# Cross attentions of a Perceiver kernel: scores of two units together, six score banks, one shared sum bank and one shared preparation bank

## The chip, the core and the metric

The kernel runs on one core of one Trainium2 chip. Its time is device microseconds of one launch. Engines are named as the profile names them: PE (TensorE, matrix products), DVE (VectorE), ACT (ScalarE), POOL (GpSimd) and SP (SyncE, which here only issues transfers). PSUM, into which PE writes, has eight banks of 128 x 512 float32.

## What is computed

Two layers of a model on `x` (4 batches, 128 rows, 128 features). Each layer adds, each after a layer norm: a cross attention to a context of 2048 rows per batch, a second attention and a feed-forward. The change touches the cross attentions alone. That of layer 0, called masked here:

```python
q, k, v = split_heads(x @ wq + bq), split_heads(ctx @ wk + bk), split_heads(ctx @ wv + bv)   # 16 heads of 8
logits = einsum('bhqd,bhkd->bhqk', q, k) / sqrt(8) + (1 - mask) * -1e9
attn = softmax(logits) * group_prob        # group_prob: 4 x 128 x 2048, the "sides" below
out = merge_heads(einsum('bhqk,bhkd->bhqd', attn, v)) @ wo + bo
```

That of layer 1, called unmasked, has no mask, no `group_prob` and no `wo`, `bo`. Everything is float32 with 128 queries, 2048 keys and 16 heads per batch.

## The kernel before, in words

`cross_attention(layer, w, masked)` (line 507) is one block in which each engine runs its own hand-written program; semaphores join them. There is no scheduler: the order in the code is the order on the engine.

**Preparation.** The context of a batch comes in four groups of 512 rows (g = 0 to 3). For each group PE turns the rows (`turn`, L705), ACT copies them (`xa_ctxT`, L890), PE forms keys (L721) and values (L727), ACT copies the keys as float16 (L895), DVE forms their float16 residual (L1019) and maximum (L1022), DVE stores the values (L1028), and in the masked layer PE turns the `group_prob` sides (L735) and ACT copies them (`xa_gpT`, L901). Keys and residuals go to a scratch in device memory (L614) and come back as a stack in two halves (`xa_kstack`, eight transfers per half, L629). Before the first batch this runs alone. For batch b + 1 it runs inside batch b, one step at a time.

**Units.** A batch is 32 units: 16 chunks of 128 keys, each in two halves of eight heads. A unit is four score products (`score`, L759), one exponential on ACT (L930, 128 x 1024), in the masked layer four denominator products of the exponentials with a column of ones (L774) and a DVE product with the sides (`weigh`, L1048), then eight value products (L782). `mix` is the denominators and values of one unit. Exponentials and weighed products lie in rings of four buffers.

**Banks before.** Scores use banks 0 to 3, two per unit; numerators 4, denominators 5 (masked); keys, sides and rows of the next group use 6; values 7. PE issues `score(u + 2)`, then `mix(u)`, then after units 2, 5 and 7 of each eight a step of preparation: keys; values and sides; rows. At a batch's end ACT copies numerators and denominators (L966, L967), masked, or DVE the numerators (L1148), PE clears the accumulator with a product of zeros (L855), and DVE inverts denominators on all 512 columns (L1073, in four parts; L1196 for the last batch). Unmasked, a product spreads the denominators first (L866). After the loop a closing block multiplies with `wo`, padded to 32 rows per head (L1185), or with an identity in the same form in the unmasked layer.

**Transfers.** All are issued by SP in program order: one buffer of context rows (L636), one of sides (L663), and the mask check's rows, 2 x (1024 + 960) KB at m = 5 and at m = 9, compared on DVE (L991). The masks of two batches must be in for the first comparison of each pair; the comparisons stand in the last eight units of batches 0 and 1.

## Time and profile before

| | |
|---|---|
| median of 3 runs | 791.57 us (782.91 to 792.14) |
| profiled execution | 791.7 us, span 790.0 us |
| PE busy | 629.4 us, 80% |
| ACT busy | 395.6 us, 50% |
| DVE busy | 382.5 us, 48% |
| POOL busy | 14.3 us, 2% |
| mean granted PE clock | 0.896 |
| moved by transfers | 62.62 MB |

The span is that of one profiled execution; 1.7 us of the 791.7 lie around it. Busy shares are averages over stages with different bounds, so they are read by stretch. A busy PE is not PE at its peak: the ends of products are modelled and overlap. A granted clock of 1.00 is 2.4 GHz and 0.50 is 1.2 GHz.

### The profile page before, as it was taken

The page shows a single profiled execution, that of the slowest core. Times are in us where ns is not written, and L with a number is a line of the kernel's source. Part 1 is how long each engine was busy: PE and PEld are TensorE (multiplying, and loading weights), DVE is VectorE, ACT ScalarE, POOL GpSimd, SP SyncE. Part 2 cuts the span into 40 slices and gives each one's busy share as a digit, 9 for nine tenths or more (in the row PEclk, how much of TensorE's full clock was granted, in tenths as well). Part 3 has the DMA queues.
Part 4 walks back from the last instruction along what each step waited for, and adds up shares of the span by engine and source line. Part 5 has one row for each costly group of instructions (what it writes and reads, how often), then busy time and mean ns, then how long its engine had stood idle before and what let it go on. Part 6 is the DMA issues. An engine that isn't in the chain of part 4 may idle for free. (4 is left out here: it accounts for less than half of the span.)

```text
span 790.0 us, 18445 instructions
## 1 busy us (share of the span) xinstructions
PE 629.4 (80%) x7825; PEld 378.2 (48%) x7825; DVE 382.5 (48%) x607; ACT 395.6 (50%) x495; POOL 14.3 (2%) x34
## 2 busy tenths in 40 slices
PE   2658898898998984489759995599999979534597
PEld 1424454454554543346758664345555544313365
DVE  2338597688889995123271444312232331434144
ACT  1336576675687860153213221388988878202221
POOL 2000000000000000000000001000000000010000
PEclk9779899998999998689959996889999998956699
DMA  3299369656236000952000002755656550001300
GB/s 78 83 162 239 84 108 225 150 82 101 63 68 109 3 2 2 228 199 96 1 2 1 1 0 61 134 82 107 109 109 108 96 81 3 1 18 62 99 1 14
DMA packets 54997, 62.62 MB, mean 79 GB/s; under 512 B 10280, under 2 KB 36864, under 8 KB 53888
## 3 DMA queue, kind: packets, MB, share of 16 engines
q1 hardware_dynamic: 54912, 61.40, 37.1%
q8 instruction: 64, 1.05, 0.6%
q14 instruction: 21, 0.17, 0.1%
HBM read 50.57 MB, written 10.81 MB: 78 GB/s over the span
## 5 line engine op out<-in xcount | busy, mean ns | idle before, releaser
L1048 DVE TENSOR_TENSOR xa_g_ring<-xa_e_ring,xa_gpT 128x1024 f32<-128x1024 f32 x128 | 153.2, 1217 | 46.9 <-ACT xa_e_ring L930 28.8
L930 ACT ACTIVATE xa_e_ring<-banks,xa_neg 128x1024 f32<-128x1024 f32 x128 | 142.0, 1114 | 28.1 <-PE banks L759 26.9
L930 ACT ACTIVATE xa_e_ring<-banks 128x1024 f32<-128x1024 f32 x128 | 122.1, 1033 | 15.2 <-PE banks L759 15.1
L759 PE MATMUL banks<-xa_q_blocks,xa_kstack 64*128 64x256 f16 x1024 | 103.4, 282 | 6.9 <-DMA xa_kstack<-k_scratch 3.0
L782 PE MATMUL banks<-xa_g_ring,xa_v 128*8 128x128 f32 x2048 | 82.6, 278 | 12.3 <-DVE xa_g_ring L1048 9.5
L774 PE MATMUL banks<-xa_e_ring,ones 128*32 128x256 f32 x1024 | 83.5, 398 | 2.0 <-ACT xa_e_ring L930 2.0
L782 PE MATMUL banks<-xa_e_ring,xa_v 128*9 128x128 f32 x2048 | 82.6, 281 | 0.0
L782 PEld LDWEIGHTS banks<-xa_g_ring,xa_v 128*8 128x8 f32 x2048 | 55.5, 91 | 43.5 <-DVE xa_g_ring L1048 18.2
L759 PEld LDWEIGHTS banks<-xa_q_blocks,xa_kstack 64*128 64x128 f16 x1024 | 29.8, 95 | 76.2 <-issue 50.9
L1019 DVE SCALAR_TENSOR_TENSOR xa_k<-banks,xa_bk,xa_k 128x512 f16<-128x512 f32 x32 | 24.0, 751 | 80.9 <-ACT xa_k L895 80.7
L782 PEld LDWEIGHTS banks<-xa_e_ring,xa_v 128*9 128x9 f32 x2048 | 43.9, 91 | 28.8 <-issue 27.9
L199 PE MATMUL banks<-ident,xn 128*128 128x128 f32 x24 | 7.5, 467 | 50.0 <-DVE xn L187 50.0
L205 ACT ACTIVATE xT<-banks 128x512 f32<-128x512 f32 x6 | 3.6, 597 | 84.9 <-PE banks L199 84.9
L890 ACT ACTIVATE xa_ctxT<-banks 128x512 f32<-128x512 f32 x32 | 19.2, 600 | 49.6 <-PE banks L705 31.7
L721 PE MATMUL banks<-xa_ctxT,xa_wk 128*128 128x512 f32 x64 | 39.2, 696 | 5.1 <-ACT xa_ctxT L890 3.4
L727 PE MATMUL banks<-xa_wv,xa_ctxT 128*128 128x128 f32 x256 | 40.3, 306 | 0.0
L705 PE MATMUL banks<-ident,xa_ctx_rows 128*128 128x128 f32 x128 | 24.5, 323 | 19.2 <-DMA xa_ctx_rows<-in_ctx_dram 19.1
L727 PEld LDWEIGHTS banks<-xa_wv,xa_ctxT 128*128 128x128 f32 x256 | 35.1, 211 | 6.4 <-issue 6.4
L1028 DVE TENSOR_TENSOR xa_v<-banks,xa_bv 128x512 f32<-128x512 f32 x32 | 22.0, 688 | 28.5 <-PE banks L727 28.5
L774 PEld LDWEIGHTS banks<-xa_e_ring,ones 128*32 128x32 f32 x1024 | 20.4, 109 | 31.5 <-issue 31.5
L895 ACT ACTIVATE xa_k<-banks,xa_bk 128x512 f16<-128x512 f32 x32 | 22.0, 687 | 25.9 <-PE banks L721 25.8
L705 PEld LDWEIGHTS banks<-ident,xa_ctx_rows 128*128 128x128 f32 x128 | 16.3, 162 | 30.8 <-issue 21.3
(286 smaller groups left out, 771.0 us busy)
## 6 DMA issues: line engine op xcount, KB each, us to landing
xa_kstack<-k_scratch SPq DMA_DIRECT2D x128, 128.0 KB, 5.8
xa_ctx_rows<-in_ctx_dram SPq DMA_DIRECT2D x32, 256.0 KB, 4.1
k_scratch<-xa_k SPq DMA_DIRECT2D x32, 256.0 KB, 2.5
xa_gp<-in_fside_BxSxS_dram SPq DMA_DIRECT2D x16, 256.0 KB, 4.5
xa_mask_rows<-in_mask_BxSxS_ik_dram SPq DMA_DIRECT2D x4, 1024.0 KB
xa_next_rows<-in_mask_BxSxS_ik_dram SPq DMA_DIRECT2D x4, 896.0 KB
ret_lam_scratch<-ret_lam SPq DMA_DIRECT2D x4, 512.0 KB, 4.0
ret_lamw<-ret_lam_scratch SPq DMA_DIRECT2D x4, 512.0 KB, 5.1
```

What stands on the lines that cost most here:

```text
L705: last = nc.tensor.transpose(rows_bank(m)[:, c * P:(c + 1) * P], ctx_rows[:, c, :], ident[:])
L721: nc.tensor.matmul(bank[6][:], wk[:], ctxT[:], start=True, stop=True).then_inc(k_summed, 1)
L727: last = nc.tensor.matmul(bank[7][:, c * P:(c + 1) * P], ctxT[:, c * P:(c + 1) * P], wv[:], start=True, stop=True)
L759: last = nc.tensor.matmul(bank[2 * hf + t][:, rr * 2 * P:(rr + 1) * 2 * P], cols(kstack[rows, b % 2, 2 * hf + rr, :], c, P), q_blocks[rows ...
L774: nc.tensor.matmul(bank[5][32 * j:32 * j + 32, 2 * hf * P:(2 * hf + 2) * P], ones32[:], e_ring[:, k, :, :].rearrange("p (t r i) q -> p t r ...
L782: last = nc.tensor.matmul(bank[4][32 * j:32 * j + VW, r * P:(r + 1) * P], v[:, b % 2, c, 4 * r + j, :], pv_in[:, k, 4 * (j // 2) + 2 * rr ...
L890: nc.scalar.activation(ctxT[:], rows_bank(m), ACT.Copy).then_inc(ctxT_out, 1)
L895: nc.scalar.activation(cols(k1, g, GK), bank[6][:], ACT.Identity, bias=bk[:]).then_inc(k1_out, 1)
L930: nc.scalar.activation(e_ring[:, k, :, :].rearrange("p (r c) t -> p r (c t)", r=2), banks[:, 2 * (k % 2):2 * (k % 2) + 2, :], ACT.Exp, bia ...
L1019: nc.vector.scalar_tensor_tensor(out=cols(k2, g, GK), in0=bank[6][:], scalar=bk[:], in1=cols(k1, g, GK), op0=ALU.add, op1=ALU.subtract).th ...
L1028: nc.vector.tensor_tensor(v[:, b % 2, CPG * g:CPG * (g + 1), :, 0:DH], bank[7][:].rearrange("p (c h d) -> p c h d", c=CPG, h=H), bcast(bv[ ...
L1048: nc.vector.tensor_tensor(g_ring[:, k, :, :], e_ring[:, k, :, :], bcast(weights, 1, 8), ALU.mult).then_inc(weighted_out, 1)
```

## The change

Scores get banks 0 to 5, three pairs, and one bank, 6, holds numerators and denominators both: the column of ones becomes nine columns of which the last is one (`den_ones`), so that denominators fall into the row behind each head's eight value rows. Bank 7 alone serves all preparation from the first batch on: keys, values, sides, rows, queries, outputs and checks. PE issues `score(t + 2)` and `score(t + 3)` together at each even unit t, then mixes t and t + 1. Steps of preparation stand after single units named in tables (`AT_...`). Outputs of the batch before are now turned by PE (four transposes), inverted on 16 columns and multiplied on DVE at unit 15; the closing block keeps a small product with `wo` in the masked layer and none in the unmasked. Rows and sides have two buffers each and are loaded two or three groups ahead; the key stack's halves are issued right behind their stores; the second half is waited for at the scores of unit 16, no longer after unit 7. The mask comparisons move to units 2 and 10 of batches 1 and 2. In the unmasked layer the rows copy moves from ACT to DVE. The copy of the identity into device memory at the start is gone.

The new code, cut to its core (four levels of indentation taken off where a line has them):

```diff
+        AHEAD = 3
+        AT_KEYS, AT_VALUES, AT_SIDES, AT_ROWS = (1, 8, 19, 26), (3, 10, 21, 28), (5, 12, 23, 30), (6, 17, 24, 31)
+        AT_LIVE, AT_QUERIES, AT_OUTPUTS, AT_SPREAD = 9, 13, 15, 16
+        AT_COMPARE = (2, 10)
+        AT_BOUNDS, AT_SUMS, AT_LIMITS, AT_DECISION = 18, 22, 26, 28
...
+    def rows_bank(m):
+        return bank[m] if m < GPB else bank[7]
+
+    def keys_bank(b):
+        return bank[7] if b else bank[6]
+
+    def queries_bank(b):
+        return bank[7] if b else bank[4]
...
+            def load_rows(m):
+                if m < NGL:
+
+                    sp.wait_ge(rows_turned, G0 + m - 1)
+                    sp.dma_start(ctx_rows[:, m % 2, :, :], rows_dram[m]).then_inc(ctx_in[m % 2], 16)
+
+            def load_sides(m):
+                if masked and m < NGL:
+
+                    sp.wait_ge(sides_turned, m - 1)
+                    b, g = divmod(m, GPB)
+                    sp.dma_start(gp[:, m % 2, :], A["fside_BxSxS2_0"][b][:, g * GK:(g + 1) * GK]
+                                 ).then_inc(side_in[m % 2], 16)
+
+            load_rows(2)
+            for m in range(NGL):
+                b, g = divmod(m, GPB)
+                if g % 2:
+                    store_keys(b, g // 2)
+                load_sides(m + 2)
+                if g % 2:
+                    stack(b, g // 2)
+                load_rows(m + 3)
...
+                b, g = divmod(m - 1, GPB)
+                if m == GPB:
+
+                    pe.wait_ge(v_out, G0 + GPB)
+                if m > GPB and g == 1:
+
+                    if b >= 2:
+                        pe.wait_ge(attended, B0 + b - 1)
+                    else:
+                        pe.wait_ge(q_parts_out, 2 * (B0 + 2))
+                if m > GPB and g != 1:
 
                     if masked:
                         pe.wait_ge(gpT_out, m)
                     else:
-                        pe.wait_ge(k2_out, G0 + m)
-                pe.wait_ge(ctx_in, 16 * (G0 + m + 1))
+                        pe.wait_ge(v_out, G0 + m)
...
+                if b:
+
+                    pe.wait_ge(k2_out, n + 1)
+                elif g:
+
+                    pe.wait_ge(v_out, n)
...
+            def sides_step(b, g):
+                m = b * GPB + g
                 if masked:
-
-                    pe.wait_ge(k2_out, n + 1)
-                    pe.wait_ge(side_in, 16 * (n + 1))
+                    if b:
+
+                        pe.wait_ge(v_out, m + 1)
+                    else:
+
+                        pe.wait_ge(k2_out, m + 1)
...
+            def outputs(b):
+
+                pe.wait_ge(acc_out, B0 + b + 1)
+                if b + 2 < B:
+
+                    pe.wait_ge(q_parts_out, 2 * (B0 + b + 3))
+                elif masked:
+                    pe.wait_ge(gpT_out, NGL)
+                else:
+                    pe.wait_ge(v_out, G0 + NGL)
+                for r in range(RT):
+                    last = nc.tensor.transpose(bank[7][:, r * P:(r + 1) * P], num[:, b, r * P:(r + 1) * P],
+                                               ident[:])
+                last.then_inc(num_turned, 1)
...
+                if u >= AHEAD:
+
+                    pe.wait_ge(exp_out, n - AHEAD + 1)
                 for rr in range(2):
-                    for t in range(2):
-                        rows = slice(64 * t, 64 * t + 64)
+                    for half in range(2):
+                        rows = slice(64 * half, 64 * half + 64)
                         last = nc.tensor.matmul(
-                            bank[2 * hf + t][:, rr * 2 * P:(rr + 1) * 2 * P],
+                            bank[2 * (u % AHEAD) + half][:, rr * 2 * P:(rr + 1) * 2 * P],
...
-                            bank[5][32 * j:32 * j + 32, 2 * hf * P:(2 * hf + 2) * P], ones32[:],
-                            e_ring[:, k, :, :].rearrange("p (t r i) q -> p t r i q", t=2, r=2)[:, j // 2, :, j % 2, :],
+                            bank[6][32 * j:32 * j + DH + 1, 2 * hf * P:(2 * hf + 2) * P], den_ones[:],
...
+            for u in range(2):
+                score(u)
+            if masked:
+
+                pe.wait_ge(gpT_out, GPB)
+            else:
+                pe.wait_ge(rings_ready, 1)
+                pe.wait_ge(k2_out, G0 + GPB)
+            for b in range(B):
+                for t in range(NU):
+                    if t % 2 == 0 and b * NU + t + 2 < B * NU:
+                        score(b * NU + t + 2)
+                        score(b * NU + t + 3)
+                    if t == 0:
+                        if b:
+
+                            pe.wait_ge(acc_out, B0 + b)
+                        nc.tensor.matmul(bank[6][:], zero_bf[:], bcast(ident_bf[:], 1, 4), start=True,
+                                         stop=False, skip_group_check=True)
+                    mix(b * NU + t)
+                    if b + 1 < B:
+                        if t in AT_KEYS:
+                            keys_step(b + 1, AT_KEYS.index(t))
+                        if t in AT_VALUES:
+                            values_step(b + 1, AT_VALUES.index(t))
+                        if t in AT_SIDES:
+                            sides_step(b + 1, AT_SIDES.index(t))
+                        if t == AT_QUERIES:
+                            queries(b + 1)
+                        if t in AT_ROWS and (b + 1) * GPB + AT_ROWS.index(t) + 1 < NGL:
+                            turn((b + 1) * GPB + AT_ROWS.index(t) + 1)
+                    if b and t == AT_OUTPUTS:
+                        outputs(b - 1)
...
+                n, k, h = U0 + u, u % 4, u % AHEAD
                 act.wait_ge(scores_out, n + 1)
-
-                act.wait_ge(mixed_out, n - 3 + MIXED_AHEAD)
+                if u >= 4:
+
+                    act.wait_ge(mixed_out, n - 3)
...
+            for u in range(AHEAD):
+                exponentials(u)
+            for b in range(B):
+                for t in range(NU):
+                    if masked and b and t == 0:
+                        act.wait_ge(mixed_out, U0 + b * NU)
+                        nc.scalar.activation(num[:, b - 1, :], bank[6][:], ACT.Copy).then_inc(acc_out, 1)
+                    if b * NU + t + AHEAD < B * NU:
+                        exponentials(b * NU + t + AHEAD)
+                    if b + 1 < B:
+                        if t in AT_KEYS:
+                            keys_step(b + 1, AT_KEYS.index(t))
+                        if t in AT_SIDES:
+                            sides_step(b + 1, AT_SIDES.index(t))
...
+            def outputs(b):
+                dve.wait_ge(num_turned, B0 + b + 1)
+                by_head = bank[7].rearrange("p (h s) -> p h s", h=H)
+                nc.vector.reciprocal(rden[:], by_head[:, :, DH]).then_inc(den_inverted, 1)
+                dve.wait_ge(den_inverted, B0 + b + 1)
+                nc.vector.tensor_tensor(att_rows[:, b, :].rearrange("p (h d) -> p h d", h=H),
+                                        by_head[:, :, 0:DH], bcast(rden[:], 2, DH),
+                                        ALU.mult).then_inc(attended, 1)
```

PE in the masked layer, first batch, around the first keys step of the next batch (L759 scores, L774 denominators, L782 values, L721 keys). Before:

```order
L759 MATMUL banks<-xa_q_blocks,xa_kstack 128x256 x4
L774 MATMUL banks<-xa_e_ring,ones 32x256 x4
L782 MATMUL banks<-xa_g_ring,xa_v 8x128 x8
L721 MATMUL banks<-xa_ctxT,xa_wk 128x512
L759 MATMUL banks<-xa_q_blocks,xa_kstack 128x256 x4
L774 MATMUL banks<-xa_e_ring,ones 32x256 x4
L782 MATMUL banks<-xa_g_ring,xa_v 8x128 x8
L759 MATMUL banks<-xa_q_blocks,xa_kstack 128x256 x4
L774 MATMUL banks<-xa_e_ring,ones 32x256 x4
```

With the change (L784 scores, L799 denominators, L808 values, L709 keys, L721 values of the context):

```order
L808 MATMUL banks<-xa_g_ring,xa_v 8x128 x8
L799 MATMUL banks<-xa_e_ring,den_ones 9x256 x4
L808 MATMUL banks<-xa_g_ring,xa_v 8x128 x8
L709 MATMUL banks<-xa_ctxT,xa_wk 128x512
L784 MATMUL banks<-xa_q_blocks,xa_kstack 128x256 x8
L799 MATMUL banks<-xa_e_ring,den_ones 9x256 x4
L808 MATMUL banks<-xa_g_ring,xa_v 8x128 x8
L799 MATMUL banks<-xa_e_ring,den_ones 9x256 x4
L808 MATMUL banks<-xa_g_ring,xa_v 8x128 x8
L721 MATMUL banks<-xa_wv,xa_ctxT 128x128 x4
L784 MATMUL banks<-xa_q_blocks,xa_kstack 128x256 x8
L799 MATMUL banks<-xa_e_ring,den_ones 9x256 x4
```

The score products now come eight at a time, the denominators and values of two units follow each other, and the keys product stands after the second mix of a pair, ahead of the scores that follow; the value products stand two units behind it.

DVE in the masked layer around the first mask comparison (L1048 weighed products, L1019 and L1022 key residual and maximum, L1028 value copy, L1038 query residuals, L991 comparison). Before, in the last eight units of batch 0:

```order
L1028 TENSOR_TENSOR xa_v<-banks,xa_bv 128x512
L1048 TENSOR_TENSOR xa_g_ring<-xa_e_ring,xa_gpT 128x1024 x2
L1038 TENSOR_TENSOR xa_q_parts<-banks,xa_q_parts 32x512 x2
L1048 TENSOR_TENSOR xa_g_ring<-xa_e_ring,xa_gpT 128x1024 x2
L991 ISA xa_mask_rows,xa_unlike<-xa_mask_rows,xa_next_rows 128x2048
L991 ISA xa_unlike 128x1
L1048 TENSOR_TENSOR xa_g_ring<-xa_e_ring,xa_gpT 128x1024
L1019 SCALAR_TENSOR_TENSOR xa_k<-banks,xa_bk,xa_k 128x512
L1022 TENSOR_REDUCE xa_kmax<-xa_k 128x1
L1048 TENSOR_TENSOR xa_g_ring<-xa_e_ring,xa_gpT 128x1024 x3
```

With the change, at the start of batch 1 (L1074 weighed products, L1031 and L1034 residual and maximum, L1042 value copy, L992 comparison):

```order
L1074 TENSOR_TENSOR xa_g_ring<-xa_e_ring,xa_gpT 128x1024 x2
L1042 TENSOR_TENSOR xa_v<-banks,xa_bv 128x512
L1074 TENSOR_TENSOR xa_g_ring<-xa_e_ring,xa_gpT 128x1024 x5
L1031 SCALAR_TENSOR_TENSOR xa_k<-banks,xa_bk,xa_k 128x512
L1034 TENSOR_REDUCE xa_kmax<-xa_k 128x1
L1074 TENSOR_TENSOR xa_g_ring<-xa_e_ring,xa_gpT 128x1024
L992 ISA xa_mask_rows,xa_unlike<-xa_mask_rows,xa_next_rows 128x2048
L992 ISA xa_unlike 128x1
L1074 TENSOR_TENSOR xa_g_ring<-xa_e_ring,xa_gpT 128x1024
L1042 TENSOR_TENSOR xa_v<-banks,xa_bv 128x512
L1074 TENSOR_TENSOR xa_g_ring<-xa_e_ring,xa_gpT 128x1024 x5
L1031 SCALAR_TENSOR_TENSOR xa_k<-banks,xa_bk,xa_k 128x512
```

The comparison stands two units into batch 1, between the keys step and the value copy of the next batch.

## Rows read from the trace of the kernel before

**Rows 1.** Busy time by stretch: stretch and length, engines with instruction counts, clock, DMA

```profile
14.75:53.10 38.35, 22.51 (x98) 15.29 (x98) 11.67 (x22) 9.98 (x17) 0.00 (x0) 0.77 0.52 118
53.10:122.40 69.30, 61.21 (x976) 32.55 (x975) 52.55 (x51) 46.26 (x51) 0.00 (x0) 0.93 0.72 145
122.40:190.95 68.55, 60.33 (x974) 32.71 (x975) 55.40 (x57) 44.58 (x49) 0.00 (x0) 0.95 0.66 139
190.95:251.35 60.40, 56.50 (x971) 30.82 (x971) 51.68 (x55) 43.88 (x48) 0.00 (x0) 1.00 0.46 84
251.35:299.90 48.55, 45.15 (x899) 22.88 (x899) 44.15 (x51) 34.00 (x31) 0.00 (x0) 1.00 0.09 11
299.90:309.60 9.70, 5.70 (x32) 5.35 (x32) 6.62 (x10) 0.00 (x0) 0.00 (x0) 0.82 0.00 0
482.00:512.80 30.80, 18.78 (x80) 13.31 (x80) 11.21 (x18) 7.89 (x14) 1.47 (x2) 0.72 0.58 116
512.80:557.20 44.40, 42.55 (x703) 22.30 (x701) 10.24 (x16) 39.03 (x46) 0.00 (x0) 0.92 0.56 102
557.20:640.70 83.50, 81.19 (x1403) 43.72 (x1403) 29.17 (x36) 73.17 (x87) 0.00 (x0) 1.00 0.56 97
640.70:678.60 37.90, 33.20 (x644) 15.87 (x644) 6.72 (x12) 28.84 (x31) 0.00 (x0) 0.91 0.23 30
678.60:691.70 13.10, 5.88 (x38) 4.76 (x34) 6.13 (x9) 0.00 (x0) 0.00 (x0) 0.84 0.00 0
178.00:186.00 8.00, 6.33 (x58) 3.77 (x60) 7.97 (x10) 1.69 (x2) 0.00 (x0) 0.57 0.19 68
```

**Rows 2.** Timeline, one masked unit: start, length, engine, line, operation

```profile
271.84 0.39 PE L759 MATMUL banks<-xa_q_blocks,xa_kstack 64*128 64x256 f16 x4
272.16 0.16 PEld L774 LDWEIGHTS banks<-xa_e_ring,ones 128*32 128x32 f32 x8 [0.21 <-issue]
272.27 1.12 ACT L930 ACTIVATE xa_e_ring<-banks,xa_neg 128x1024 f32<-128x1024 f32 x1 [0.22 <-PE banks L759]
272.61 0.62 PE L782 MATMUL banks<-xa_g_ring,xa_v 128*8 128x128 f32 x16
273.17 0.39 PE L759 MATMUL banks<-xa_q_blocks,xa_kstack 64*128 64x256 f16 x4
```

**Rows 3.** Timeline of PE, the first scores of the masked layer

```profile
52.14 1.03 PE L759 MATMUL banks<-xa_q_blocks,xa_kstack 64*128 64x256 f16 x8
...
54.07 0.60 PE L759 MATMUL banks<-xa_q_blocks,xa_kstack 64*128 64x256 f16 x4
```

**Rows 4.** Timeline of ACT, eight unmasked exponentials

```profile
641.44 7.44 ACT L930 ACTIVATE xa_e_ring<-banks 128x1024 f32<-128x1024 f32 x8 [0.76 <-PE banks L759]
```

**Rows 5.** Groups by line: count, busy us, mean ns of one, idle before

```profile
L1048 DVE TENSOR_TENSOR xa_g_ring<-xa_e_ring,xa_gpT 128x1024 f32<-128x1024 f32 x128 | 153.2, 1217 | 46.9 <-ACT xa_e_ring L930 28.8 <-issue 14.9
...
L1019 DVE SCALAR_TENSOR_TENSOR xa_k<-banks,xa_bk,xa_k 128x512 f16<-128x512 f32 x32 | 24.0, 751 | 80.9 <-ACT xa_k L895 80.7
...
L991 DVE CUSTOM_DVE_ANT_0 xa_mask_rows<-xa_mask_rows,xa_next_rows 128x2048 int32<-128x2048 int32 x4 | 9.1, 2283 | 0.0
...
L1196 DVE RECIPROCAL xa_den<-banks 128x512 f32<-128x512 f32 x2 | 6.7, 3354 | 3.3 <-PE banks L1181 3.3
```

**Rows 6.** PE's waits (total, times, longest) and timeline rows of SP and PE

```profile
PE banks L705 <- DMA xa_ctx_rows<-in_ctx_dram: 19.1, 7, 6.6
...
PE banks L735 <- DMA xa_gp<-in_fside_BxSxS_dram: 5.4, 2, 2.9
...
499.12 3.60 SPq L629 DMA_DIRECT2D xa_kstack<-k_scratch  x8
...
510.82 1.09 PE L705 MATMUL banks<-ident,xa_ctx_rows 128*128 128x128 f32 x4 [4.78 <-DMA xa_ctx_rows<-in_ctx_dram]
```

**Rows 7.** Timeline of PE, a batch boundary and a spread product

```profile
122.40 0.61 PE L855 MATMUL banks<-ident_bf,zero_bf 128*128 128x512 bf16 x2 [1.67 <-ACT xa_den L967]
...
586.76 1.02 PE L866 MATMUL banks<-xa_num,spread_den 128*128 128x512 f32 x2
```

524 lines of the change are left out of this document (220 added, 304 removed).

## Prediction

> **What bounds the kernel now.** I read the table of busy time by stretch first [rows 1], because the change touches only the two cross attentions. Their rows (all but the last) add up to 505 of the 790.0 us: 295 masked, 210 unmasked. The retention, the band attention and both feed-forwards keep their code. In every batch row PE is busy 88 to 97% of the time; DVE comes next in the masked layer and ACT in the unmasked one. So PE's order decides inside a batch. The preparation rows differ: PE is busy 22.5 of 38.35 us and 18.8 of 30.8.
>
> The timeline of one masked unit shows PE with no gap: scores 0.32 us, denominators 0.45, values 0.56, sum 1.33 [rows 2]. An unmasked unit has no denominators: 1.33 - 0.45 = 0.88. Beside it ACT takes 7.44 / 8 = 0.93 us for each unmasked exponential [rows 4]. There ACT is already slower than PE per unit and catches up only during PE's preparation steps.
>
> **Term 1, pairs.** At half clock eight score products take 1.03 us and four take 0.60 [rows 3]: a second group adds 0.43, which is 0.21 at full clock, while its slot is 0.32. So 0.11 of each slot is the passage to the next kind of product. Values and denominators stream the same number of float32 columns on the same four column tiles, yet the slots are 0.56 and 0.45 [rows 2]: another 0.11, paid when scores follow. The pair pays each once instead of twice: 0.22 per pair, 3.5 us in 16 pairs; scores are 0.53, two masked mixes 1.91. In batches 0 to 2 eight of the 16 preparation steps stand between the two mixes of a pair and give back 0.11 each: 2.6 us remain. Bounds: 0, if the passage is paid anyway, to 3.5.
>
> **Term 2, new waits.** Keys, values, sides and the rows of the next chunk now share bank 7. Each step must find its predecessor read out, and most stand only two units apart. Where the first stands after an odd unit (1, 3, 5 and 19, 21, 23), PE issues the next pair's scores only after it, but ACT and DVE do that pair's first exponential and product before their part of the step. Values after keys at unit 1: from the start of the scores, 0.43 to the exponential, 1.12 for it [rows 2], 1.22 for DVE's product, 0.75 for the key residual [rows 5] = 3.5. PE fills 2.44 until then. It stands 1.0 us. Sides after values: the same path ends in the value copy, taken like the residual: 1.0 again. Rows after sides at unit 6: 0.43 + 1.12 + 0.6 for the sides' copy = 2.1 against 0.53 + 0.9: 0.65. Two such groups and 0.3 at each of the other two: 5.9 us in masked batches 0 to 2 each. Unmasked, values after keys: 0.43 + 0.93 + 0.7 for the key copy + 0.75 = 2.8 against 0.53 + 1.0: 1.3 twice, with the others 3.1 us.
> The outputs of the batch before (unit 15, batches 1 and 2) wait for DVE's two query residuals of unit 13, behind unit 16: 0.43 + 1.12 + 1.22 + 1.4 = 4.1 against 2.4, 1.7 us; the rows at unit 17 then wait 0.9 for DVE's part of the outputs. Together 2.6, unmasked 1.8.
> The mask comparisons, 2.28 us each on DVE [rows 5], move to units 2 and 10 of batches 1 and 2. Unit 6's product and the value copy queue behind the first, and PE's sides wait for that copy: 1.4 more, the second 0.4: 1.8. Before, they and the reciprocals stood in the last eight units of a batch.
> At a boundary ACT must do unit 2's exponential and a rows copy before it copies the accumulator: PE waits about 2.0 us (1.5 where no rows follow); the old wait is 1.67 [rows 7].
> These prices are sums of durations on one path. Lower bound 0, where ACT and DVE run further ahead than I think; upper bound double, if DVE falls a whole step behind.
>
> **Term 3, transfers.** Rows and sides are loaded two ahead. Before, PE waited 19.1 us for context rows and 5.4 for sides [rows 6]; 13.2 of both stands in the masked preparation. More loads now stand ahead of PE's first product, the output weights and biases among those it waits for: +1.1. That would clear the first accumulator at 53.10 - 13.2 + 1.1 = 41.0. But chunk 4's rows queue behind the first half of the key stack. Unmasked, that stack is issued from 499.12 and the rows behind it reach PE at 510.82 [rows 6], 11.7 later. Now it follows the second chunk's keys, half of the way from 15.8 to 41 plus 3 for the store, about 32: rows at 43.7, cleared at 44.8 against 53.10, **-8.3** (bounds -12 and -2). In the unmasked layer nothing ahead of those 499.12 changes: **-1.5**.
> The masks now leave at about unit 17 of batches 0 and 1 instead of at the start. They are 3.8 MB each time, 20 us at 145 / 0.72 = 200 GB/s of a full DMA share [rows 1]; the 15 units and steps to their use last about 28. Hidden; up to 5 us if not.
> The second key half is needed at unit 16 and no longer after unit 7, so it no longer stops PE in the last unmasked batch, nor does the lower clock after that stop follow.
>
> **Term 4, ends.** A reciprocal of the whole accumulator is 3.35 us [rows 5]; now 16 columns are inverted after four transposes. Masked tail, 9.70 with DVE busy 6.62 [rows 1]: out go 3.35, a product of 0.7 and 2.3 of the 3.1 in which DVE waits; in come about 2.6 of transposes, copies and a small product: **-3.7**. Unmasked, 13.10: out go 3.35, 0.7 and PE's products, 5.9; in come 1.4: **-8.6**.
>
> **The sum, by rows 1.** PE's own work in a masked batch is its busy time in batch 2, at full clock: 56.5, less 2.6 is 53.9. Batch 0: 53.9 + 5.9 + 2.0 = 61.8 against 69.30, **-7.5**; its old half-clock stretch and side wait vanish. Batch 1: 53.9 + 0.5 for the output transposes + 5.9 + 2.6 + 1.8 + 2.0 + 1 for gaps of no clear cause = 67.7 against 68.55, **-0.8**. Batch 2, which had no masks and few waits: 53.9 + 0.5 + 5.9 + 2.6 + 1.8 + 1.5 = 66.2 against 60.40, **+5.8**. Batch 3: 45.15 - 3.5 + 0.5 + 1.5 behind the range check = 43.7 against 48.55, **-4.9**. Unmasked batch 0: 44.40 - 2.6 + 3.1 + 0.8 = 45.7, **+1.3**. Batches 1 and 2: 81.19 less two spread products of 0.9 [rows 7] and 5.2, plus 1.0, 6.2, 3.6 and boundaries of 1.4 = 86.4 against 83.50, **+2.9**. Batch 3 is bounded by ACT: 32 x 0.93 + 1.7 = 31.5 against 37.90, **-6.4**. With -8.3, -1.5, -3.7 and -8.6: **-31.7**. The profiled execution took 791.7 us, as the median 791.57 did: **760 us**.
>
> **The clock.** With PE waiting before and in it, the stretch of 178 to 186 ran at 0.57 of the full clock; but masked batch 3 kept 1.00 although PE idles 3.4 of its 48.55 us in short waits [rows 1]. My waits are like the latter, so the sum takes none of it. The Trainium skill, "TensorE: Matmul & The Clock Gate", section "A second HAM failure mode: psum-queue depth-cycling", says the opposite: a kernel that cycles through PSUM banks idles in small pieces often enough that the clock swings between its two levels. By it the time would be that of the first rival.
>
> **Rivals.**
> (a) Slower than before: the waits of term 2 bring the clock to its lower level in each of the 12 odd groups and after the four output waits. Some 6 us there do what 3 would do: 16 x 3 = 48, 808 us. It decides from about 11 such stretches. For: three waits within 10 us of a group. Against: batch 3. 0.07.
> (b) No new waits, since the engines run ahead: 26.5 masked and 12.9 unmasked less, 721 us; half of them, 740. Against: in program order nothing lets DVE pass. 0.12.
> (c) The loads gain little: stack or masks land late, preparation -2, masks +5: 771. 0.13.
> (d) The change doesn't speed up the units, since each group of products pays its passage: 22.6 more (six batches at 2.6, two at 3.5), 783 us. Against: rows 3. 0.10.
> Forecast: 0.58.
>
> **Numbers.** 2% of 791.6 is 15.8, about what a measurement tells from no change: faster is below 775.8. Faster: the forecast, (b), most of (c): 0.80. Same: (d) and parts of (a) and (c): 0.15. Slower, over 807.4: the worse half of (a): 0.05. The range reaches down to (b) with half the waits and up past (d), 738 to 784; outside are full (b) and (a).
>
> **What would show it.** Score products in groups of eight, at 0.53 us; a masked pair in 2.44, an unmasked one between 1.54 and 1.86; waits of about 1 us before the value and side products at units 3, 5, 21, 23, released by the key residual and the value copy; masked batch 2 longer than before; the first accumulator cleared at 44.8; a last unmasked batch near 31. I am wrong if those waits are missing, if PE's clock dips inside batches 1 and 2, or if DVE waits for the masks.

## The result, and the profile after

The changed kernel takes **767.48 us** (median of 4 runs, 765.51 to 769.03) against 788.12 for the kernel before (4 runs beside it, 782.91 to 792.14): ratio 0.973, 95% interval 0.969 to 0.977. The forecast was 760 us in a range of 738 to 784. Against the profiled execution before, whose span was 790.0 us, the span is 766.6: 23.4 us gained where 31.7 were forecast.

The same table by stretch as [rows 1], of the changed kernel (same columns; a batch again runs from one clearing of the accumulator to the next):

```profile
15.93:46.84 30.91, 20.21 (x106) 14.11 (x107) 11.96 (x23) 11.32 (x18) 0.00 (x0) 0.90 0.70 149
46.84:111.38 64.54, 56.10 (x976) 32.91 (x974) 49.95 (x50) 43.92 (x51) 0.00 (x0) 0.97 0.73 152
111.38:179.81 68.43, 58.40 (x978) 34.17 (x978) 51.95 (x54) 42.54 (x49) 0.00 (x0) 0.95 0.63 141
179.81:248.24 68.43, 58.92 (x974) 34.16 (x974) 51.46 (x54) 42.17 (x48) 0.00 (x0) 0.93 0.35 66
248.24:290.59 42.35, 40.74 (x894) 24.60 (x894) 38.67 (x47) 31.14 (x30) 0.00 (x0) 1.00 0.12 15
290.59:298.40 7.81, 3.46 (x17) 2.56 (x16) 3.22 (x10) 0.77 (x2) 0.00 (x0) 0.66 0.00 0
474.19:503.13 28.94, 15.77 (x88) 11.05 (x88) 13.77 (x22) 7.58 (x10) 0.00 (x0) 0.79 0.59 117
503.13:545.72 42.59, 38.54 (x704) 24.17 (x702) 13.22 (x20) 35.84 (x42) 0.00 (x0) 0.98 0.62 105
545.72:632.91 87.19, 76.82 (x1406) 48.96 (x1407) 26.93 (x43) 68.42 (x79) 0.00 (x0) 0.98 0.53 90
632.91:662.34 29.43, 27.58 (x638) 17.28 (x638) 3.92 (x16) 28.22 (x31) 0.00 (x0) 1.00 0.28 36
662.34:666.17 3.83, 0.66 (x4) 0.42 (x4) 1.93 (x4) 0.00 (x0) 0.00 (x0) 0.88 0.00 0
```

Read it beside [rows 1] in two columns. The length: masked batch 2 grew from 60.40 to 68.43, masked batch 3 fell from 48.55 to 42.35, unmasked batch 3 from 37.90 to 29.43. And length less PE's busy time, which is PE's idle time: 3.9 us in masked batch 2 before, 9.5 now. The kernel before gave PE more to do and kept it busy; the changed one gives it less and lets it stand. That its busy time in masked batch 2 is still the longer one, 58.92 against 56.50, is the clock: without dips the same products take 54.51 (kernel e4 below). The clock column holds what the forecast had left out: 0.93 in masked batch 2, where it was 1.00.

What PE waited for in masked batches 0 to 2 and then in unmasked 0 to 2 (total us, times, longest us):

```profile
PE banks L736 <- DVE xa_v L1042: 8.1, 6, 2.1
PE banks L721 <- DVE xa_k L1031: 6.5, 6, 1.2
PE banks L857 <- ACT xa_num L968: 5.4, 3, 2.0
PE banks L765 <- DVE xa_q_parts L1052: 4.1, 2, 2.0
PE banks L697 <- ACT xa_gpT L916: 2.5, 5, 0.5
...
PE banks L721 <- DVE xa_k L1031: 8.3, 6, 1.6
PE banks L765 <- DVE xa_q_parts L1052: 3.9, 2, 1.9
PE banks L857 <- ACT xa_e_ring L943: 1.7, 2, 0.8
```

These are the waits of term 2 by name: values (L721) behind the key residual, sides (L736) behind the value copy, outputs (L765) behind the query residuals, the clearing (L857) behind the accumulator's copy. Together 40.5 us. One of them, the sides after unit 5 of masked batch 1, on the three engines:

```profile
119.77 1.16 PE L721 MATMUL banks<-xa_wv,xa_ctxT 128*128 128x128 f32 x8 [1.06 <-DVE xa_k L1031]
120.86 0.61 PE L784 MATMUL banks<-xa_q_blocks,xa_kstack 64*128 64x256 f16 x8
...
125.44 0.66 PE L736 MATMUL banks<-ident,xa_gp 128*128 128x128 f32 x4 [1.82 <-DVE xa_v L1042]
...
121.30 2.12 ACT L943 ACTIVATE xa_e_ring<-banks,xa_neg 128x1024 f32<-128x1024 f32 x2 [1.92 <-PE banks L784]
...
121.36 2.28 DVE L992 CUSTOM_DVE_ANT_0 xa_mask_rows<-xa_mask_rows,xa_next_rows 128x2048 int32<-128x2048 int32 x1
123.57 1.22 DVE L1074 TENSOR_TENSOR xa_g_ring<-xa_e_ring,xa_gpT 128x1024 f32<-128x1024 f32 x1
124.70 0.68 DVE L1042 TENSOR_TENSOR xa_v<-banks,xa_bv 128x512 f32<-128x512 f32 x1
```

PE has the values' sums ready when the next scores start, at 120.86. DVE could copy them then, but its next instructions are the comparison and unit 6's product. The latter also needs an exponential of scores that PE issued only after the values. The copy ends at 125.4, and the sides wait for it.

### The profile page after: what moved, and what is told of

Its sections match the earlier page's. It is cut to its first block and busy times, and to the rows that moved or that the text cites. A ratio compares the mean times of both kernels' runs of the same rounds, so it can differ in the third digit from the quotient of the medians.

```text
span 766.6 us, 18346 instructions
## 1 busy us (share of the span) xinstructions
PE 596.1 (78%) x7793; PEld 384.7 (50%) x7793; DVE 363.9 (47%) x615; ACT 380.0 (50%) x478; POOL 12.8 (2%) x30
## 5 line engine op out<-in xcount | busy, mean ns | idle before, releaser
L1074 DVE TENSOR_TENSOR xa_g_ring<-xa_e_ring,xa_gpT 128x1024 f32<-128x1024 f32 x128 | 153.2, 1221 | 60.0 <-ACT xa_e_ring L943 49.0
L943 ACT ACTIVATE xa_e_ring<-banks,xa_neg 128x1024 f32<-128x1024 f32 x128 | 137.9, 1114 | 80.8 <-PE banks L784 80.8
L808 PE MATMUL banks<-xa_g_ring,xa_v 128*8 128x128 f32 x2048 | 84.5, 283 | 2.9 <-DVE xa_g_ring L1074 2.7
L799 PE MATMUL banks<-xa_e_ring,den_ones 128*9 128x256 f32 x1024 | 83.6, 396 | 0.0
L784 PE MATMUL banks<-xa_q_blocks,xa_kstack 64*128 64x256 f16 x1024 | 81.5, 279 | 2.1 <-ACT xa_e_ring L943 2.1
L808 PEld LDWEIGHTS banks<-xa_g_ring,xa_v 128*8 128x8 f32 x2048 | 57.6, 93 | 35.3 <-DVE xa_g_ring L1074 6.6
L808 PE MATMUL banks<-xa_e_ring,xa_v 128*9 128x128 f32 x2048 | 74.6, 277 | 0.8 <-ACT xa_e_ring L943 0.6
L784 PEld LDWEIGHTS banks<-xa_q_blocks,xa_kstack 64*128 64x128 f16 x1024 | 40.2, 96 | 39.7 <-issue 26.2
L808 PEld LDWEIGHTS banks<-xa_e_ring,xa_v 128*9 128x9 f32 x2048 | 47.7, 91 | 24.0 <-issue 22.1
L1031 DVE SCALAR_TENSOR_TENSOR xa_k<-banks,xa_bk,xa_k 128x512 f16<-128x512 f32 x32 | 23.9, 748 | 55.9 <-ACT xa_k L907 55.7
L721 PE MATMUL banks<-xa_wv,xa_ctxT 128*128 128x128 f32 x256 | 36.8, 288 | 14.8 <-DVE xa_k L1031 14.8
L709 PE MATMUL banks<-xa_ctxT,xa_wk 128*128 128x512 f32 x64 | 37.6, 670 | 8.4 <-DVE xa_ctxT L1023 5.6
L721 PEld LDWEIGHTS banks<-xa_wv,xa_ctxT 128*128 128x128 f32 x256 | 31.8, 195 | 21.8 <-DVE xa_k L1031 19.5
L799 PEld LDWEIGHTS banks<-xa_e_ring,den_ones 128*9 128x9 f32 x1024 | 20.0, 91 | 22.5 <-issue 21.3
L187 PEld LDWEIGHTS banks<-ident,xn 128*128 128x128 f32 x24 | 4.3, 179 | 52.9 <-DVE xn L175 51.5
L1023 DVE COPY xa_ctxT<-banks 128x512 f32<-128x512 f32 x16 | 11.0, 689 | 30.8 <-PE banks L697 30.8
```

Source lines behind the costliest of these rows:

```text
L709: nc.tensor.matmul(keys_bank(b)[:], wk[:], ctxT[:], start=True, stop=True).then_inc(k_summed, 1)
L721: last = nc.tensor.matmul(bank[7][:, c * P:(c + 1) * P], ctxT[:, c * P:(c + 1) * P], wv[:], start=True, stop=True)
L784: last = nc.tensor.matmul(bank[2 * (u % AHEAD) + half][:, rr * 2 * P:(rr + 1) * 2 * P], cols(kstack[rows, b % 2, 2 * hf + rr, :], c, P), q ...
L799: nc.tensor.matmul(bank[6][32 * j:32 * j + DH + 1, 2 * hf * P:(2 * hf + 2) * P], den_ones[:], e_ring[:, k, :, :].rearrange("p (t r i) q -> ...
L808: last = nc.tensor.matmul(bank[6][32 * j:32 * j + VW, r * P:(r + 1) * P], v[:, b % 2, c, 4 * r + j, :], pv_in[:, k, 4 * (j // 2) + 2 * rr ...
L943: nc.scalar.activation(e_ring[:, k, :, :].rearrange("p (r c) t -> p r (c t)", r=2), banks[:, 2 * h:2 * h + 2, :], ACT.Exp, bias=cols(neg, ...
```

## The experiments

The cause named by the forecast is an order: at an odd unit t PE issues the step first and the scores of unit t+3 after it, while ACT and DVE have unit t+3's exponential and product first and their part of the step after them. The rival is that bank 7 can't be read out faster. The other questions are what a pair is worth, what bounds the preparation, what the comparisons cost, and what brings the clock down. The kernels ran in four groups on different chips, each beside the kernel before, whose medians there were 788.12 (the changed kernel), 788.35 (e1 to e4), 789.24 (f2 to f4, g1) and 790.05 us (f4 once more, h1, h2). A difference of one or two microseconds between kernels of different groups says nothing.

**Steps first at odd units (e1).** On ACT, and in the same way on DVE with `weigh` (and `outputs` ahead of it):

```diff
-    if b * NU + t + AHEAD < B * NU:
+    if t % 2 == 0 and b * NU + t + AHEAD < B * NU:
         exponentials(b * NU + t + AHEAD)
     ...  (keys, sides, queries, spread, rows)
+    if t % 2 and b * NU + t + AHEAD < B * NU:
+        exponentials(b * NU + t + AHEAD)
```

> The changed kernel with one difference: after an odd unit, ScalarE and VectorE take their part of that unit's step (copy, residual, value copy, outputs) ahead of unit t+3's exponential and weighed product, which can't start before PE has finished the step anyway. Nothing is added or left out. Theory A (the waits of term 2 come from that order, and they also bring the clock down after the outputs' wait): the waits of 1.0 to 1.3 us ahead of values and sides at units 3, 5, 21 and 23, of 0.5 ahead of rows at 6 and 24, and of 2.0 ahead of the outputs disappear; in the changed kernel's trace PE waits 14.8 + 8.1 + 2.5 + 8.0 = 33 us in them, of which some is in the preparation. About 28 us less than the changed kernel, some 740 us. Rival B (bank 7 cannot be read out faster: the copies themselves fill the time, so the wait only changes its releaser): within 5 us of the changed kernel.

Measured: 735.58 us (734.09 to 735.8), ratio to the kernel before 0.932, 0.927 to 0.936; 32 us less than the changed kernel. Its waits in masked batches 0 to 2, and its three masked batches by stretch:

```profile
PE banks L857 <- ACT xa_num L968: 4.8, 3, 1.6
PE banks L736 <- DVE xa_v L1044: 3.0, 2, 1.5
...
PE banks L765 <- DVE xa_q_parts L1054: 1.8, 2, 0.9
```

```profile
47.60:106.55 58.95, 56.51 (x976) 33.18 (x974) 48.87 (x50) 43.88 (x51) 0.00 (x0) 0.96 0.78 163
106.55:167.60 61.05, 55.13 (x978) 33.11 (x978) 51.36 (x54) 42.41 (x49) 0.00 (x0) 1.00 0.76 161
167.60:227.01 59.41, 55.52 (x974) 33.12 (x974) 51.36 (x54) 41.93 (x48) 0.00 (x0) 0.97 0.41 78
```

The waits for keys and rows are gone from the list, the sides wait only twice, behind the comparison. No copy became faster (a value copy takes 686 ns in both kernels), so the rival falls: the order was the cause. Masked batch 2 is 9.0 us shorter, 3.4 of which is PE busy time, that is clock, and 5.6 idle time. Theory A expected 28 us and got 32. Over the eight batches of both layers PE's idle time fell by 23.6 us and its busy time by 7.6, so the waits alone gave less than expected and the clock the rest.

**Scores of one unit at a time (e2)**, against e1:

```diff
-    if t % 2 == 0 and b * NU + t + 2 < B * NU:
-        score(b * NU + t + 2)
-        score(b * NU + t + 3)
+    if b * NU + t + 2 < B * NU:
+        score(b * NU + t + 2)
```

> To be read against the kernel with the steps first (e1). Scores of one unit at a time again: unit t+2's scores ahead of every unit t, and therefore steps ahead of exponential and product at every unit. Banks, tables and everything else as in the changed kernel. Theory A (each change of kind of product costs 0.11 us, term 1): a masked pair 2.62 instead of 2.40 and an unmasked one 1.76 instead of 1.54 where no step stands between; 22.6 us more than e1. Rival (a group of score products costs the same alone, or the passage is covered): the same time as e1 within 4 us.

Measured: 749.00 us (747.33 to 752.76), ratio 0.951, 0.945 to 0.956: 13.4 us above e1. The last masked batch, which has no steps, in e2 and then in e1, and two units in e2's timeline:

```profile
227.06:273.01 45.95, 43.93 (x898) 22.38 (x898) 39.79 (x47) 32.67 (x30) 0.00 (x0) 1.00 0.08 11
```

```profile
227.01:269.01 42.00, 40.73 (x894) 24.58 (x894) 38.78 (x47) 31.10 (x30) 0.00 (x0) 1.00 0.12 15
```

```profile
262.56 0.39 PE L784 MATMUL banks<-xa_q_blocks,xa_kstack 64*128 64x256 f16 x4
262.88 0.62 PE L799 MATMUL banks<-xa_e_ring,den_ones 128*9 128x256 f32 x8
263.32 0.62 PE L808 MATMUL banks<-xa_g_ring,xa_v 128*8 128x128 f32 x16
263.87 0.39 PE L784 MATMUL banks<-xa_q_blocks,xa_kstack 64*128 64x256 f16 x4
```

A unit takes 1.31, two 2.62, where a pair takes 2.40 in the changed kernel (its score products start at 262.41 and next at 264.81 us): 0.22 per pair as term 1 said. The batch loses 3.95 us. But the whole is 13.4 and not 22.6. The masked batches with steps lost only 1.0, 1.4 and 0.7, since e1 still had 2.4 to 5.9 us of PE idle time in each into which the added work fell, and the last unmasked batch 1.8 of 3.5 (31.23 against 29.43), since ACT bounds it. And pairing costs 1.0 at the start of a layer: the scores of unit 3 must be issued with those of unit 2 and wait for the first exponential. The singles clear the accumulator 2.4 us after chunk 4's rows are taken up, the changed kernel 3.4. Chunk 4's rows also came 2.1 us earlier in e2's profiled execution (42.10 against 44.16 us), which the edit does not touch.

**Rows ahead of the stack (e3).** `load_rows(4)` issued ahead of `stack(0, 0)`.

> The changed kernel with chunk 4's context rows issued ahead of the first half of the first key stack instead of behind it, in both layers. In the changed kernel PE waits 6.6 and 7.3 us for these rows. Theory A (the stack itself takes the DMA engines until then, so the scores wait for it in place of the rows): the wait moves from the transposes of chunk 4 to the scores, and about 1 us is gained in each layer, 2 in all, too little to tell. Rival (the order of the queue is the loss): about 6 in each layer, 12 less, 755 us.

Measured: 763.66 us (762.78 to 766.61), ratio 0.968, 0.963 to 0.972, an interval that overlaps the changed kernel's. The wait moved, as theory A said. Chunk 4's transposes wait 0.53 us and the first scores stand:

```profile
45.89 1.46 PE L787 MATMUL banks<-xa_q_blocks,xa_kstack 64*128 64x256 f16 x12 [7.18 <-issue]
```

The profile names no releaser; the only thing that these products wait for and that isn't long done is the stack. That is an inference, not a record of the trace. The accumulator was cleared 1.5 us later in the masked layer; counted from the end of masked batch 3 it was cleared 2.6 us earlier in the unmasked one.

**Without the comparisons (e4).** The check of equal mask rows is left out.

```diff
-    nc.vector.tensor_tensor_reduce(mask_rows..., ALU.subtract, ALU.max, unlike[:, b:b + 1])
+    nc.vector.memset(unlike[:, b:b + 1], 0.0)
```

> The changed kernel without the four mask comparisons on VectorE (2.28 us each); the masks are loaded as before, and a memset of a column stands in the comparison's place, so the check of equal mask rows is left out. Theory A (term 2: a comparison delays the value copy behind it, 1.4 us at unit 2 and 0.4 at unit 10, and nothing else): 3.6 us less than the changed kernel, 764 us, and masked batches 1 and 2 about 66.6 instead of 68.4. Rival B (the comparisons hold VectorE back so that the clock dips in batches 1 and 2 come from them): 8 us less or more. Rival C (hidden): no difference.

Measured: 758.14 us (756.86 to 761.13), ratio 0.962, 0.957 to 0.967: 9.3 us less, so rival B by its number. But masked batch 0, in which no comparison stands, is 1.15 us shorter too (63.39), and both kernels meet the same wait at the boundary behind it, 1.97 us for the accumulator's copy. The changed kernel, four microseconds each before and behind 112.00:

```profile
108.00:112.00 4.00, 2.03 (x33) 1.02 (x25) 2.33 (x2) 2.92 (x5) 0.00 (x0) 1.00 0.84 152
112.00:116.00 4.00, 4.00 (x50) 2.04 (x42) 1.23 (x1) 0.33 (x1) 0.00 (x0) 0.57 1.06 121
```

and the same two stretches of the program in e4, where they lie 0.96 us earlier:

```profile
107.04:111.04 4.00, 2.03 (x33) 1.02 (x25) 2.34 (x2) 2.92 (x5) 0.00 (x0) 1.00 0.81 151
111.04:115.04 4.00, 4.00 (x82) 2.26 (x78) 1.23 (x1) 1.28 (x2) 0.00 (x0) 1.00 1.07 123
```

The first lines are the same to 0.01 us of PE's busy time, and so are PE's eight waits of 0.4 us and more from the start of masked batch 0 to the boundary behind it, each 0.95 or 0.96 us earlier in e4. Behind them the clock is at its lower level in one and at its upper in the other, 50 products against 82. So not all of the 9.3 is the comparisons' doing. Masked batches 1 and 2 are 2.7 and 4.7 us shorter (65.69 and 63.78) at a clock of 1.00, and PE's busy time in them fell by 3.4 and 4.4, which is the clock alone; the idle time hardly changed. The sides waited 2.7 us in them instead of 6.0, but the rows 4.0 instead of 1.7, and a pause of 1.5 that names no releaser appeared. What the comparisons cost apart from the clock stays open here.

**Shifted (g1).** Three more zero products ahead of the first clearing of each layer.

> The changed kernel with three more zero products ahead of the clearing of the first accumulator in each of the two layers (0.54 us each at half clock, 1.6 together): the batches that follow keep their code and their waits and only begin 1.6 us later. Theory A (whether a wait of about 2 us brings the clock down depends on the moment at which it falls, since two kernels with the same waits around the boundary between masked batches 0 and 1 had the clock at 0.5 and at 1.00 behind it): single batches differ from the changed kernel's by 1 us or more in either direction, and their granted clock with them; the total lies anywhere between 764 and 774. Rival B (the same waits bring the same clock): every batch within 0.3 us of the changed kernel's, the total 770.7.

Measured: 765.55 us (762.79 to 771.07), ratio 0.973, 0.966 to 0.980: no difference in the total. Its masked batches 1 and 2 by stretch:

```profile
109.85:176.65 66.80, 56.84 (x978) 33.36 (x978) 51.96 (x54) 42.52 (x49) 0.00 (x0) 0.97 0.66 144
176.65:244.46 67.81, 57.45 (x974) 33.72 (x974) 51.47 (x54) 42.12 (x48) 0.00 (x0) 0.95 0.38 67
```

The same code as in the changed kernel, 1.6 and 0.6 us shorter, the third unmasked batch by 1.4 with its clock at 1.00 instead of 0.96. The second unmasked batch is the same to the hundredth, 43.47. Rival B (same waits, same clock) falls. The shift was not the 1.6 us that was meant: the rows of chunk 4 came 1.1 us earlier in this execution, so batch 0 began only 0.14 us later than the changed kernel's. It was 1.7 us shorter, but not by the shift: the added products ran in the stretch at half clock, and the first units behind them already at full clock. Batches 1 and 2 then began 1.5 and 3.2 us earlier than in the changed kernel, and the third unmasked batch 3.2 earlier. They meet the same waits (1.97 at each boundary, 2.05 ahead of the outputs, 2.12 ahead of the sides of batch 2), and another set of them is followed by a lower clock: those that end at 142, 177 and 191 us, but not those at 110, 212 and 607.

**Filled waits (h2).** Products that add zero stand where PE waits inside a batch:

```diff
+    if t in (3, 5, 21, 23):
+        fill(3)
     if t in AT_VALUES:
         values_step(b + 1, AT_VALUES.index(t))
     ...
     if b and t == AT_OUTPUTS:
+        fill(7)
         outputs(b - 1)
```

> The changed kernel with products that add zero to the accumulator (128x512 bf16, about 0.22 us each) put where PE waits inside a batch: three ahead of the step after units 3, 5, 21 and 23, seven ahead of the outputs. The waits at batch boundaries and in the preparation stay bare. Theory A (PE standing idle is what brings the clock down): the four dips inside batches of the changed kernel (from 146, 194, 214 and 610 us on) are gone and the granted clock is 1.00 there, worth 6 us, while the fill ahead of the last batches' outputs, where nothing waited, costs 1.5 twice: 764 us. Rival B (the dips follow something else than PE's idle time, as time itself): the same number of dips, and the time 3 us above the changed kernel, 770.

Measured: 770.05 us (764.78 to 774.08), ratio 0.975, 0.968 to 0.983. Masked batches 0 to 2 and the two unmasked ones behind the first:

```profile
46.63:109.76 63.13, 57.70 (x988) 33.25 (x986) 49.96 (x50) 43.91 (x51) 0.00 (x0) 0.99 0.75 156
109.76:176.02 66.26, 59.54 (x997) 34.24 (x997) 51.96 (x54) 42.54 (x49) 0.00 (x0) 1.00 0.66 145
176.02:242.81 66.79, 60.57 (x993) 34.25 (x993) 51.48 (x54) 42.06 (x48) 0.00 (x0) 0.97 0.41 69
...
543.71:588.69 44.98, 42.55 (x724) 25.83 (x725) 13.77 (x22) 34.83 (x41) 0.00 (x0) 1.00 0.55 95
588.69:632.53 43.84, 41.97 (x721) 25.41 (x721) 13.17 (x21) 33.87 (x40) 0.00 (x0) 1.00 0.48 82
```

In time this is rival B's number and in the clock it is theory A: all dips inside batches are gone; one is left, behind the bare boundary at 176, beside those that begin in the preparations. The masked batches 0 to 2 gained 1.4, 2.2 and 1.6 us; the last batch of each layer, 2.9 and 1.9 longer, and the unmasked ones with steps, 0.1 to 1.6 longer, took it back. The 19 filling products of masked batch 1 add 4.5 us of busy time (59.54 against 55.03 in e4, both at a clock of 1.00), 0.24 each, and take away 3.3 us of idle time. In the last masked batch the seven products take 1.5 us; another 1.2 of the 2.9 is a pause that names no releaser. So padding the idle time is no remedy here.

Taken alone the vanished dips would not show the cause, since e4, with bare waits, had only one dip inside a batch. All traces together do. Leaving out the boundaries and what begins in a preparation, the four kernels with the changed kernel's order and bare waits (itself, e3, e4, g1) have 4, 5, 1 and 2 dips inside batches; h2 and all seven executions with the steps first at odd units (e1, e2, f2, f3, f4 twice, h1) have none. PE's idle time brings the clock down; which wait does it is not settled by its length.

**The boundary (f2), on e1.** The accumulator's copy at unit 31, ahead of the rows copy and the next exponential:

```diff
-    if masked and b and t == 0:
-        act.wait_ge(mixed_out, U0 + b * NU)
-        nc.scalar.activation(num[:, b - 1, :], bank[6][:], ACT.Copy).then_inc(acc_out, 1)
+    if masked and b + 1 < B and t == NU - 1:
+        act.wait_ge(mixed_out, U0 + (b + 1) * NU)
+        nc.scalar.activation(num[:, b, :], bank[6][:], ACT.Copy).then_inc(acc_out, 1)
```

> The kernel with the steps first at odd units (e1), and in it the accumulator of a batch is copied out at unit 31 as soon as that unit is mixed, ahead of the rows copy and of the next exponential on ScalarE (masked) and of the rows copy on VectorE (unmasked). Nothing is added or left out. Theory A (the copy is late because of what stands ahead of it): PE's waits ahead of the clearing product, 4.8 us at three masked and 2.0 at three unmasked boundaries in e1, disappear; with the half-clock units behind the second masked boundary 7 to 8 us less than e1, about 728. Rival (the wait only moves to the keys at unit 1 or to the first weighed products, as the next exponential and rows copy now start later): within 3 us of e1.

Measured: 727.88 us (723.68 to 728.82), ratio 0.921, 0.915 to 0.927. Theory A, to the microsecond: the waits ahead of the clearing are gone from the masked batches, and of the 2.0 us in the unmasked ones 0.3 is left.

**The comparisons at units 4 and 16 (f3), on e1.** `AT_COMPARE = (4, 16)`.

> The kernel with the steps first at odd units (e1), and in it the two mask comparisons of masked batches 1 and 2 stand at units 4 and 16 instead of 2 and 10. Theory A (at unit 2 the comparison stands ahead of the value copy of unit 3): the wait of 1.48 us ahead of the sides at unit 5 disappears in both batches, and PE's wait ahead of the outputs shrinks: 3 to 5 us less than e1, about 731. Rival (VectorE has no room for 2.28 us anywhere): a wait for a weighed product of about the same length appears at units 6 to 8 and the time stays within 2 us of e1. Second rival: the masks of batch 2, now let go at unit 16 of batch 1, land late, and VectorE waits for them.

Measured: 730.49 us (728.36 to 731.39), ratio 0.926, 0.921 to 0.932: 5 less than e1, though the two intervals overlap (0.927 to 0.932). In the trace the waits of sides and outputs are gone from the masked batches, and DVE never waits for a mask: theory A.

**All four (f4)**, e1 with f2, f3 and e3.

> The changed kernel with the steps first at odd units, the early copy at the boundary, the comparisons at units 4 and 16 and chunk 4's rows ahead of the first key stack. If the gains of the four (32 measured, 7 and 4 forecast, 4 measured) add up: 721 us. If they lean on the same waits and clock dips: about 727.

Measured: 723.45 us (720.28 to 725.14), ratio 0.918, 0.912 to 0.923, and once more 724.53 (719.38 to 728.82), 0.917, between the sum and the case where they overlap. Its masked batches:

```profile
48.96:103.91 54.95, 54.85 (x975) 32.42 (x974) 48.37 (x49) 42.72 (x49) 0.00 (x0) 0.99 0.81 173
103.91:159.28 55.37, 54.90 (x979) 32.60 (x978) 51.09 (x53) 42.47 (x49) 0.00 (x0) 1.00 0.78 172
159.28:214.25 54.97, 54.27 (x975) 32.20 (x974) 50.96 (x53) 42.14 (x49) 0.00 (x0) 1.00 0.48 90
```

PE is busy for all but 0.1 to 0.7 us of each. Here PE bounds the batch and nothing else does.

> The kernel with the four edits once more, word for word, on the chip of the quarters kernel: 723 us as before, so that the two can be compared side by side.

**Quarters (h1), on f4.** The first half of batch 0's stack in two parts, the first issued after chunk 0's keys.

```diff
-    if g % 2:
-        store_keys(b, g // 2)
+    if m < 2:
+        store_keys(0, 0, m)          # a quarter: 512 keys
+    elif g % 2:
+        store_keys(b, g // 2)
     ...  (stack in the same way)
+    if b == 0 and t == NU // 4:
+        pe.wait_ge(stack_in, ...)    # the second quarter
```

> The kernel with the four edits (f4), and in it the first half of batch 0's key stack goes out and comes back as two quarters: the first quarter is stored and stacked after chunk 0's keys, the second after chunk 1's, in both layers; units 0 to 7 wait for the first quarter only. Theory A (in the preparation the scores wait for the stack's transfer, 7.2 us masked and 3.8 unmasked in the kernel with the rows first): those waits disappear, the half-clock start of batch 0 with them, 8 to 11 us less than f4, some 713. Rival (the DMA engines are full in that stretch, share 1.0 to 1.2, and what is moved ahead pushes the rows and sides of chunks 1 to 3 back by as much): a wait for context rows or sides appears in its place and less than 3 us are gained.

Measured: 719.64 us (717.44 to 727.14), ratio 0.915, 0.908 to 0.922, against 724.53 beside it: about half of what was expected, and the intervals overlap. The masked accumulator is cleared at 44.06 instead of 48.96 (49.88 in f4's second execution), but a wait of 2.32 us for chunk 3's rows appeared and that for the first exponential grew from 0.41 to 0.94, and in the unmasked layer, where chunk 3's rows are now waited for 4.33 us, nothing was gained (from the end of masked batch 3 to the clearing 211.8 us, in f4 209.5 and 210.9). Both theories hold a part. This is the fastest kernel measured here; that it beats f4 isn't shown.

## Why the prediction was right, and where it was off

**Term 1, pairs: the price was right.** 0.22 per pair, measured by undoing it; 2.40 for a masked pair where 2.44 was forecast, and 1.54 for an unmasked one. Rival (d) is refuted. The bounding of the last unmasked batch by ACT was right in kind (PE busy 27.6 of 29.43, ACT 28.2) and 2.1 us too dear: 32 exponentials at 0.92 and nothing on top.

**Term 2, waits: right in place and cause, a little dear in sum.** 1.0 to 1.2 at values, 1.0 at sides, 1.8 behind the comparison (2.1 in batch 2), 0.5 at rows where 0.65 stood, 2.0 at outputs for 1.7, 2.0 at the boundary. e1 shows the order as the cause by removing it. The rows after the outputs wait 0.2 once, not 0.9 each time; but in e4, where no dip followed the masked outputs, they wait 1.01 both times. At half clock PE comes later and the same wait is hidden. All of PE's idle time in masked batches 1 and 2 is 10.0 and 9.5 us, where the forecast's waits and gaps add up to 13.3 and, without the gaps, 11.8; that hid a part of the next step's error. In the unmasked layer the waits came as forecast but batch 0 came out at 42.59 instead of 45.7: the forecast had started from the whole old length, 44.40, with 1.85 us of idle time in it and busy time of which part was spent at the lower clock [rows 1: 0.92].

**The clock: the step that failed.** The sum took nothing for it, arguing that short waits had left it at 1.00 in masked batch 3 before. The forecast had itself named dips inside batches 1 and 2 as a sign of being wrong, and they came. But the changed kernel's trace has eight dips in the cross attentions: at 47, 112, 146, 180, 194, 214, 503 and 610 us, five of them in masked batches 1 and 2. The first of each layer, at 47 and 503, are the ends of stretches that begin in the preparation; six began in batches. All six began within about a microsecond of the end of a wait of 1.9 to 2.1 us: two at boundaries, three ahead of outputs and one ahead of the sides. Of such long waits there were seven, and only the one that ended at 567 us left the clock up. e4, with none in those batches, puts 3.4 and 4.4 us of PE's busy time on them, about 1.6 each. Masked batch 2 was forecast at 66.2 and took 68.43; without the clock's 4.4 it would have been 64.0. Rival (a) had the mechanism, with 16 such stretches at 3 us; there were six at half the price. What the forecast couldn't have read from the rows is which waits would do it. Of some ten waits of 0.5 to 2 us in a batch the shorter ones did nothing in the changed kernel, but in e1 a wait of 1.64 did (at 168 us), and in e4 five of the six waits of 1.9 to 2.0 didn't. The Trainium skill, "TensorE: Matmul & The Clock Gate", section "A second HAM failure mode: psum-queue depth-cycling", says that idling in small pieces makes the clock swing; the traces agree in kind, by the count under h2, but the clock still averaged 0.93 to 0.97 over masked batches 0 to 2.

**Term 3, transfers: the rows came when forecast, the clearing later.** Chunk 4's rows were taken up at 43.41 against a forecast of 43.7. From there to the clearing 1.1 us was allowed and 3.4 were needed: chunk 4's transposes and the first scores ran at half clock behind a wait of 6.55 us, and unit 3's scores waited for the first exponential. So -6.3 instead of -8.3. In the unmasked layer the preparation from its first product to the clearing takes 28.9 us before and after: the wait of 7.3 us for chunk 4's rows took all that the other loads gave. e3 shows that these rows are not the bound either: with them out of the way the scores still wait, by all signs for the stack. The masks were hidden, as forecast.

**Term 4, ends.** Unmasked 3.83 us against a forecast of 4.5 (13.10 before). Masked 7.81 against 6.0: the reciprocal went from 3.35 to 0.26, but DVE's wait ahead of the residual sum, 2.27 before and meant to vanish, became 3.09. The last batch's transposes, copy and product now stand in it one behind the other.

**Not in the sum.** The parts that the change doesn't touch became 1.5 us longer between the two cross attentions and 2.1 after the second. In the first, 1.3 of it arises in the feed-forward's first products, and it is the clock again: behind the same wait of 0.30 us they ran at half clock for 3.2 us before (from 407.64) and for 6.1 in the changed kernel (from 396.18). In the second, 1.0 lies in the wait for the first normalized rows; why is open. The stretches then sum up: masked -11.2, the parts between +1.5, unmasked batches and end -15.8, the rest +2.1 make -23.4.

Against the forecast of -31.7, lost are 5.6 us in masked batches 0 to 2 (the clock, about 9, less waits that were priced too high), 3.5 in the two preparations, 1.8 at the masked end, 0.8 in unmasked batches 1 and 2 and 3.6 in untouched parts; the last batches gave 1.3 and 2.1, unmasked batch 0 3.1 and the unmasked end 0.7 more than forecast. The difference is 8. That the total came so near is in part luck: 15.3 us of misses on one side and 7.2 on the other, and the waits that were priced too high hid a part of the clock that was not priced at all.

## What to carry to other kernels

When one engine issues its work in a new order, give the engines that read it the same order: here three engines kept the same unit numbers, and moving two engines' copies ahead of two operations that couldn't start yet was worth 32 us, more than the change itself. To find such a place, look in the list of waits for one that repeats with the same length and the same releaser, and then for what stands ahead of the releaser on its own engine. Price idle time in the main engine twice, once as time and once as clock, and undo a part singly before believing its share: a saving in a place where the engine idles anyway shows only in part (here 0.7 to 1.4 us of 2.6 in a masked batch of e1).

## What the runs showed of the hardware

The same wait of 1.97 us, behind the same four microseconds of work, brought the granted clock to 0.57 in one kernel and left it at 1.00 in another that ran 0.96 us ahead (e4). Each of the five dips in masked batches 1 and 2 of the changed kernel cost about 1.6 us of PE's time, and in g1 masked batch 1, the same code begun 1.5 us earlier, was 1.6 us shorter. Dips inside batches were seen in the four traces with the changed kernel's order and bare waits (12 dips) and in none of the eight in which these waits are shorter or filled. Two kernels can't be told apart by a microsecond on such a batch.

A half of the key stack is issued in 3.6 us, and what is queued behind it reached PE 12 us after its first issue (31.20 to 43.41), with the DMA engines' share at 1.0 to 1.2 and 102 to 156 GB/s for most of that time: on this path the engines are full at under half of the 408 GB/s that the trace shows at 44 us.

In a few kernels PE stood 1.5 us inside a batch with "issue" as the only reason: up to 160.7 us in e1, where the DMA engines' share was 0.91 to 1.06, and up to 121.1 in e4, where it was 0.18. In the changed kernel neither pause is there. The cause is open.
